# GpSimd's products ahead from the second group on, its pair additions from the third, and the order of ScalarE's copies and gates' exponential

## The chip, the cores and the metric

The kernel runs on one core of one Trainium2 chip. The metric is the device time of one execution in microseconds (us), the median of several runs. Engines are named as in the profile: PE is TensorE (PEld its weight loads), DVE is VectorE, ACT is ScalarE, POOL is GpSimd, SP is the engine whose queue issues nearly all transfers.

## The reference, cut to what matters

All arithmetic is float32; 16 x 512 = 8192 tokens of 128 numbers each.

```python
xn = layernorm(x)
q, k, v = xn @ w_q + b_q, xn @ w_k + b_k, xn @ w_v + b_v     # 16 heads of 8
scores = einsum('bhsd,bhskd->bhsk', q, k_win) / sqrt(8)      # window of 7 tokens, -3 to +3
attn = softmax(where(valid, scores, -inf))
attention = einsum('bhsk,bhskd->bhsd', attn, v_win) @ w_o + b_o
top_gates, top_idx = top_k(xn @ Wg.T + bg, 2)                # 8 experts
gates = softmax(top_gates)
h = gelu(einsum('nd,erd->enr', xn, W1), approximate=False)   # rank 64 per expert
experts = sum over the two chosen of gates * 2 * (h @ W2)
out = x + attention + experts
```

## The kernel before, in words

Each of the 128 partitions holds 64 consecutive tokens. They are worked off in 8 groups of 8 tokens a partition, each group in two halves h = 0, 1 of 4 tokens. There is no planner: every engine has its program written out by hand, in a block of its own, and the engines meet by semaphores only. A first part (group 0 and the start of the later ones) is written out, then `body(t)` runs for t = 1 to 7 on each engine, unrolled. It is a software pipeline. In `body(t)` the attention of group t is computed, the experts' hidden values of group t+1, the projections of group t+2 and the normalisation and transposition of group t+3; the last sums of group t-1 are finished. "Iteration t" is `body(t)`.

The steps that the change and the prediction touch:

- DVE `products(t, h)` (L885, instruction at L903) multiplies q, in a PSUM bank `qbank[h]`, with the keys in `KV` for the places of the window, into `prod[h]`, for each token and place 128 products. Where `by_pool(t)` is 2, DVE makes only the last 5 of the 7 places (128x2560 in place of 128x3584), and POOL makes the first 2 ahead of time in `products_ahead(t)` (L485, instruction at L496, one of 128x1024 per half) into `ahead[h]`, which are places of `KV` that are not in use. `by_pool` is 2 from `AHEAD_FROM` on.
- Scores: half 0 is summed over the 8 numbers of a head by PE (`scores_T`, L1172, through ACT's copy L662, and `scores`, L1182), with a rest by DVE L925; half 1 by DVE's `scores` (L911, and L916 for the places made ahead). Softmax follows on DVE and ACT (L948 to L1020).
- DVE `weighted(t, h)` (L969) multiplies the probabilities in PSUM with the values in `KV`, into `prod[h]`, 7 places of 128x512, and signals `s_pv`.
- PE `attention_out(t, h)` adds the 7 places by transposing matmuls that accumulate in `chain[h]`: 28 matmuls, 7 for each of 4 tokens (L1234). For `PAIR_FROM <= t < PAIR_TO` POOL first adds place 1 to place 0 in `pair(t, h)` (L470, 128x512); PE then does 20 matmuls of places 2 to 6 (L1254), waits for the pair, and does 4 more (L1258). DVE's `products(t+1, h)` waits for that sum (`s_oT`), since it overwrites `prod[h]`. `pair(t, 0)` is the last step of POOL's `body(t)`; `pair(t, 1)` is in `body(t+1)`, inside `gated(t+1, 0)`, ahead of its fourth multiplication.
- POOL `gated(t, h)` (L482) multiplies the hidden values of group t with the gates spread over the partitions, four instructions of 128x512 a half. `weigh(t+1)` (L448, L463) makes the gates of the next group from the exponential `g_exp`; from iteration 2 on it stands between the two halves of `gated`. Then come `result` (L439), which adds the attention and the experts' output of group t-1 to `X`, `products_ahead(t+1)`, `scale_group(t+4)` (L392) and `pair(t, 0)`.
- The gates' way: POOL `weigh` -> PE transposes them (`gates_T`, L1230; PE's `project` of group t+2 is queued behind) -> ACT copies (`gates_in`) -> SP writes them to DRAM (L351) and reads them back to all partitions in four transfers (L360) into `spread_gates`. There is one such buffer: SP waits until the previous group's `gated` is done, and ahead of that stands `store(n-2)`, which waits for POOL's `result`.
- ACT `gate_exp(t+1)` (L657, with a table load) and `transposed_in(t+2)` (L576), which copies the transposed x out of PSUM as a high part `x_hi`; DVE's `low_part(t+2)` (L850) needs that copy and stands between its two `products`. ACT's `q_in(t, 1)` (L639) stands just ahead of both.
- PE `experts_out(t, h)` (L1190, L1193) waits for `gated(t, h)`.

Of the kernel before, what the change touches and what calls it, by code (L numbers as in the profile page):

```python
# [7 lines left out]
HEADS, HEAD_DIM = 16, 8  # L8
# [16 lines left out]
GROUPS = PER // GROUP  # L25
HALF = GROUP // 2
# [5 lines left out]
PLACES = K0 + SLOTS  # L32
HALO_HALVES = ((0, HALF), (HALF, HALO))
HD = HALF * DIM
# [21 lines left out]

NORM_STEPS = 10
EARLY = 5
PAIR_FROM, PAIR_TO = 1, 6
AHEAD = 2  # L60
AHEAD_FROM = 2
VAR_STEPS = 5
TOP_STEPS = 4
GATE_STEPS = 5
# [15 lines left out]
def past(n, least):  # L80

    return not isinstance(n, int) or n >= least


def active(n):

    return not isinstance(n, int) or 0 <= n < GROUPS


def projected(n, j):  # L90

    return n * GROUP + j + 1


def attention_and_experts(nc, x, w_proj, b_proj, w1, wo, bo, w2, const, out):
# [6 lines left out]
    with ExitStack() as ctx:  # L102
        def sb(name, shape, dt=f32):
            return ctx.enter_context(nc.sbuf_tensor(name, shape, dt))
# [9 lines left out]
        KV = sb("KV", [P, PLACES, DIM])  # L114
# [11 lines left out]
        def row_buffers(name, count):  # L126
# [10 lines left out]
        prod = [sb(f"prod{h}", [P, WINDOW, HD]) for h in range(2)]  # L137
# [22 lines left out]
        gates_dram = nc.dram_tensor("gates_dram", (EXPERTS, GROUP * P), f32, kind="Internal").ap()  # L160


        ahead = [KV[:, AHEAD * HALF * h:AHEAD * HALF * (h + 1), :].rearrange("p (k j) n -> p k (j n)", k=AHEAD)
                 for h in range(2)]

        early_at = [0, 0]

# [125 lines left out]
        def windows(place, first):  # L293

            a = KV[:, bass.ds(first + place, HALF), :]
            return bass.AP(a.tensor, a.offset, [list(a.ap[0]), [DIM, WINDOW], [1, HD]])

        def by_pool(t):

            return AHEAD if t >= AHEAD_FROM else 0  # L300

        def aheads(t, h):

            return 2 * (t - AHEAD_FROM) + h + 1

        def spread(a, *dims):

            return bass.AP(a.tensor, a.offset, [list(a.ap[0]), *map(list, dims)])
# [72 lines left out]
        def _(pool):  # L381
# [43 lines left out]
            def inverse_root(i, rows, a, b):  # L425

                pool.wait_ge(s_var, VAR_STEPS * (i + 1))
                rstd = rows[3]
                nc.gpsimd.tensor_tensor(rstd[:, a:b], rstd[:, a:b], minus_half[:, 0:b - a], ALU.pow)\  # L429
                    .then_inc(s_pow, 1)  # L430
# [11 lines left out]
            def weigh(n):  # L442

                step = [0]

                def op(out, in0, in1, alu):
                    step[0] += 1
                    nc.gpsimd.tensor_tensor(out, in0, in1, alu).then_inc(s_weigh, 1)  # L448
                    pool.wait_ge(s_weigh, GATE_STEPS * n + step[0])

                def by_token(a):
                    return spread(a, [EXPERTS, GROUP], [1, EXPERTS])

                pool.wait_ge(s_gexp, n + 1)
                op(g_first[:], g_exp[:], minus_one, ALU.subtract)
                op(g_first[:], g_first[:], minus_one, ALU.pow)
                op(g_second[:], g_exp[:], g_first[:], ALU.mult)
                pool.wait_ge(s_top, TOP_STEPS * (n + 1))
                for sel, weight in ((g_sel1, g_first), (g_sel2, g_second)):
                    op(by_token(sel[:]), by_token(sel[:]), spread(weight[:, 0:1], [1, GROUP], [0, EXPERTS]), ALU.mult)  # L460
                if past(n, 1):
                    pool.wait_ge(s_gT, n)
                nc.gpsimd.tensor_tensor(spread(gates[:, 0:1], [1, GROUP], [GROUP, EXPERTS]), by_token(g_sel1[:]),  # L463
                                        by_token(g_sel2[:]), ALU.add).then_inc(s_gate, 1)
                assert step[0] == GATE_STEPS
# [19 lines left out]
            def products_ahead(n):  # L485

                pool.wait_ge(s_qkv_sb, projected(n, GROUP - 1))
                for h in range(2):
                    if n == AHEAD_FROM:
                        pool.wait_ge(s_q, 4)  # L490
                    elif h == 0:
                        pool.wait_ge(s_scT, n)
                    else:
                        pool.wait_ge(s_score[1], n)
                    slot = n * GROUP + h * HALF
                    nc.gpsimd.tensor_tensor(ahead[h][:], spread(KV[:, slot, 0:1], [0, AHEAD], [1, HD]),  # L496
                                            spread(windows(K0, slot), [DIM, AHEAD], [1, HD]),
                                            ALU.mult).then_inc(s_ahead, 1)

            def body(t):  # L500
# [7 lines left out]
                for h in range(2):  # L508
                    result(t - 1, h)
                if AHEAD_FROM <= t + 1 < GROUPS:  # L510
                    products_ahead(t + 1)
# [22 lines left out]
            gated(0, 0)  # L534
            gated(0, 1)
            weigh(1)
            inverse_root(6, group_rows, 0, GROUP)
            for t in range(1, GROUPS):
                body(t)
# [3 lines left out]
        def _(act):  # L543
# [27 lines left out]
            def transposed_in(n, b, halves=range(2)):  # L571

                for h in halves:
                    act.wait_ge(s_xT, 2 * n + h + 1)
                    rows = slice(h * HALF, (h + 1) * HALF)
                    act.activation(x_hi[b][:, rows, :], turned(n)[h][:], ACT.Copy).then_inc(s_xraw, 1)  # L576
# [70 lines left out]
            def attention_in(t, h):  # L647
                act.wait_ge(s_oT, 2 * t + h + 1)
                if past(t, 1):
                    act.wait_ge(s_res, 2 * t + h - 1)  # L650
                act.activation(oT_sb[h][:], chain[h][:], ACT.Copy).then_inc(s_oT_sb, 1)  # L651
# [21 lines left out]
                act.activation(y_sb[h][:], ybank[h][:], ACT.Copy).then_inc(s_y_sb, 1)  # L673

            def body(t, odd):
                if active(t + 1):
                    gate_exp(t + 1)
                if active(t + 2):
                    transposed_in(t + 2, odd)
                attention_in(t - 1, 1)  # L680
                output_in(t - 1, 0)
                scores_in(t)
                output_in(t - 1, 1)
                if active(t + 1):
                    gates_in(t + 1)
                if active(t + 2):
                    group_in(t + 2, range(0, 5))
                elif t + 2 == GROUPS:
                    halo_end_in()
                exponentials(t, 0)  # L690
                if active(t + 2):
                    group_in(t + 2, (5,))
                exponentials(t, 1)
                if active(t + 2):
                    group_in(t + 2, (6, 7))
                if active(t + 3):
                    normalise(t + 3)
                if active(t + 1):
                    hidden(t + 1, range(0, 3))
                    q_in(t + 1, 0)  # L700
                    hidden(t + 1, range(3, 6))
                if active(t + 1):
                    attention_in(t, 0)
                    hidden(t + 1, (6, 7))
                    q_in(t + 1, 1)
# [50 lines left out]
        def _(dve):  # L756
# [150 lines left out]
            def scores(t):  # L907

                dve.wait_ge(s_qk, 2 * t + 2)
                n = by_pool(t) * HW  # L910
                last = nc.vector.tensor_reduce(qbank[1][:, n:HALF * WH],  # L911
                                               spread(prod[1][:, by_pool(t), 0:1],
                                                      [HEAD_DIM, HALF * WH - n], [1, HEAD_DIM]), AX, ALU.add)
                if n:
                    dve.wait_ge(s_ahead, aheads(t, 1))
                    last = nc.vector.tensor_reduce(qbank[1][:, 0:n],  # L916
                                                   spread(ahead[1][:, 0, 0:1], [HEAD_DIM, n], [1, HEAD_DIM]),
                                                   AX, ALU.add)
                last.then_inc(s_score[1], 1)

# [173 lines left out]
        def _(pe):  # L1094
# [61 lines left out]
            def scores_T(t):  # L1156

                if past(t, 1):
                    pe.wait_ge(s_oT_sb, 2 * t - 1)
                else:  # L1160
                    pe.wait_ge(s_gT_sb, 1)
                early = by_pool(t) * HW // P
                if early:
                    pe.wait_ge(s_ahead, aheads(t, 0))
                for c in range(TURNED[t]):
                    if c == early:
                        pe.wait_ge(s_qk, 2 * t + 1)
                    src = ahead[0] if c < early else prod[0]
                    first = src[:, c * P // HW:c * P // HW + 1, 0:1]
                    for d in range(HEAD_DIM):  # L1170
                        p = bass.AP(first.tensor, first.offset + d, [list(first.ap[0]), [HEAD_DIM, P]])
                        last = nc.tensor.matmul(chain[0][:, c * P:(c + 1) * P], p, ident,  # L1172
                                                is_transpose=True, start=d == 0, stop=d == HEAD_DIM - 1)
                last.then_inc(s_scT, 1)
# [235 lines left out]
```

## Time and profile before

| | us |
|---|---|
| median of 3 runs | 272.67 |
| lowest, highest | 271.93, 273.15 |
| the profiled execution's own time | 273.14 |
| its span | 271.3 |
| outside the span | 1.84 |

All durations below come from the profiled execution. Times of rows are from the start of its span. The granted TensorE clock is full in all 40 slices of the span. A row of a timeline gives the start, the time from the start of the first to the end of the last instruction, the engine, the line, what is written and read, how many instructions are merged, and in brackets the engine's idle time just before with what ended it. Overlaps of successive instructions make a row some 0.05 us longer than the step it takes.

### The profile page before, as it was taken

The numbers are of one execution on the slowest core, as the hardware profiler recorded it, in microseconds if no ns is written. First come the engines' busy times: TensorE is split into PE (matmuls) and PEld (weight loads), VectorE is DVE, ScalarE is ACT, GpSimd is POOL, SyncE is SP. The second block draws the span as 40 slices with busy tenths as digits, with TensorE's granted clock in tenths as the row PEclk, the third lists the DMA queues.
The fourth block names the chain that finished last, engine by engine and source line by source line (L and its number), as shares of the span: only waits on it lengthen the run. The fifth ranks groups of instructions, "written<-read, shape, count | busy, mean of one in ns | idle before, by whom it ended". The sixth has DMA issues, their size and how long they took to land.

```text
span 271.3 us, 5126 instructions
## 1 busy us (share of the span) xinstructions
PE 250.5 (92%) x1816; PEld 230.3 (85%) x1816; DVE 246.0 (91%) x516; ACT 168.0 (62%) x444; POOL 185.1 (68%) x196
## 2 busy tenths in 40 slices
PE   3988988889999789999999999999999989999995
PEld 3576878778999669998999889988998889899985
DVE  4979989999999968999799999997999879979993
ACT  1499986885459474876578675967564634444111
POOL 2634219902799979997999699919994599639400
PEclk9999999999999999999999999999999999999999
DMA  7655493005912670059004920285027700491102
GB/s 234 200 156 156 117 203 78 0 0 87 206 26 85 152 157 2 30 148 210 8 4 129 213 51 0 85 200 110 5 82 157 155 0 2 146 226 23 76 4 77
DMA packets 13399, 27.12 MB, mean 100 GB/s; under 512 B 1079, under 2 KB 2750, under 8 KB 13374
## 3 DMA queue, kind: packets, MB, share of 16 engines
q1 hardware_dynamic: 12940, 26.15, 40.1%
q10 hardware_dynamic: 434, 0.65, 0.7%
q8 instruction: 14, 0.23, 0.4%
q14 instruction: 11, 0.09, 0.1%
HBM read 22.34 MB, written 4.46 MB: 99 GB/s over the span
## 4 chain that ended last, share of the span: by engine, by line
PE 23%; POOL 21%; DVE 21%; DMA 19%; ACT 9%; issue 4%; SPq 2%; POOLq 0%; ACTq 0%; DVEq 0%
DMA spread_gates<-gates_dram 14%; POOL hid L482 13%; PE ybank L1193 5%; PE front L1217 4%; DMA gates_dram<-gT 4%; PE chain L1234 3%; DVE qbank L911 3%; DVE prod L969 3%; POOL X L439 3%; PE front L1124 2%; DVE prod L903 2%; POOL g_first L448 2%; POOL prod L470 2%; ACT hid L622 2%; PE chain L1217 2%
## 5 line engine op out<-in xcount | busy, mean ns | idle before, releaser
L482 POOL TENSOR_TENSOR hid<-hid,spread_gates 128x512 f32<-128x512 f32 x64 | 80.3, 1286 | 22.4 <-DMA spread_gates<-gates_dram 20.4
L969 DVE TENSOR_TENSOR prod<-qbank,KV 128x3584 f32<-128x3584 f32 (+2 forms) x19 | 62.1, 3292 | 0.0
L1193 PEld LDWEIGHTS ybank<-w_sb,hid 128*128 128x128 f32 x512 | 59.7, 192 | 0.7
L1193 PE MATMUL ybank<-w_sb,hid 128*128 128x128 f32 x512 | 59.7, 275 | 0.0
L903 DVE TENSOR_TENSOR prod<-qbank,KV 128x2560 f32<-128x2560 f32 (+1 forms) x16 | 49.4, 3085 | 6.5 <-PE chain L1258 5.0
L622 ACT ACTIVATE hid<-front 128x512 f32<-128x512 f32 x48 | 27.5, 594 | 11.8 <-PE front L1217 9.6
L496 POOL TENSOR_TENSOR KV<-KV 128x1024 f32<-128x1024 f32 x12 | 28.3, 2386 | 0.0
L429 POOL TENSOR_TENSOR group_rstd<-group_rstd,const_sb 128x8 f32<-128x8 f32 (+1 forms) x6 | 8.6, 1433 | 24.3 <-DVE group_rstd L790 24.3
L911 DVE TENSOR_REDUCE qbank<-prod 128x320 f32<-128x2560 f32 (+1 forms) x8 | 24.7, 3093 | 0.2
L1254 PE MATMUL chain<-const_sb,prod 128*128 128x128 f32 x200 | 23.5, 273 | 0.0
L1254 PEld LDWEIGHTS chain<-const_sb,prod 128*128 128x128 f32 x200 | 22.3, 140 | 0.8
L1217 PE MATMUL front<-x_hi,w_lo 128*128 128x512 f32 x48 | 20.7, 431 | 1.6 <-ACT logit L612 1.0
L651 ACT ACTIVATE oT_sb<-chain 128x512 f32<-128x512 f32 x14 | 8.4, 600 | 19.4 <-PE chain L1258 12.4
L1124 PE MATMUL front<-wp_lo,x_hi 128*128 128x392 f32 x48 | 17.1, 357 | 3.0 <-DVE x_lo L850 1.7
L606 ACT ACTIVATE KV<-front 128x256 f32<-128x256 f32 x48 | 18.7, 389 | 1.4 <-PE front L1124 1.4
L645 ACT ACTIVATE qbank<-qbank 128x448 f32<-128x448 f32 x16 | 8.4, 528 | 17.7 <-DVE qbank L954 17.3
L559 ACT ACTIVATE xn<-X,group_shift,group_rstd 128x127 f32<-128x127 f32 x48 | 19.1, 513 | 0.0
L1217 PE MATMUL front<-x_hi,w_hi 128*128 128x512 f32 x48 | 19.0, 395 | 0.0
L1217 PE MATMUL front<-x_lo,w_hi 128*128 128x512 f32 x48 | 18.9, 394 | 0.0
L439 POOL TENSOR_TENSOR X<-X,oT_sb 128x512 f32<-128x512 f32 x14 | 17.6, 1285 | 0.0
L1172 PE MATMUL chain<-const_sb,prod 128*128 128x128 f32 x144 | 17.4, 275 | 0.0
L1172 PEld LDWEIGHTS chain<-const_sb,prod 128*128 128x128 f32 x144 | 16.8, 193 | 0.1
(163 smaller groups left out, 592.9 us busy)
## 6 DMA issues: line engine op xcount, KB each, us to landing
spread_gates<-gates_dram SPq DMA_DIRECT2D x32, 512.0 KB, 9.2
X<-in_x_dram SPq DMA_DIRECT2D x7, 512.0 KB, 3.4
out_dram<-X SPq DMA_DIRECT2D x7, 512.0 KB, 2.8
X<-in_x_dram SPq DMA_DIRECT2D x2, 256.0 KB, 3.9
out_dram<-X SPq DMA_DIRECT2D x2, 256.0 KB, 2.0
prod<-in_x_dram SPq DMA_DIRECT2D x2, 168.0 KB, 4.8
prod<-in_w_dram ACTq DMA_DIRECT2D x1, 256.0 KB, 5.1
w_sb<-in_w_dram SPq DMA_DIRECT2D x1, 256.0 KB, 4.1
```

What stands on the lines that cost most here:

```text
L439: nc.gpsimd.tensor_tensor(xs, xs, y_sb[h][:].rearrange("p (j n) -> p j n", j=HALF), ALU.add).then_inc(s_res, 1)
L482: nc.gpsimd.tensor_tensor(hid[:, i, :], hid[:, i, :], spread_gates[:, m, h * HD:(h + 1) * HD], ALU.mult).then_inc(s_hidg, 1)
L496: nc.gpsimd.tensor_tensor(ahead[h][:], spread(KV[:, slot, 0:1], [0, AHEAD], [1, HD]), spread(windows(K0, slot), [DIM, AHEAD], [1, HD]), AL ...
L622: act.activation(hid[:, i, :], rounds[i % 3][:], ACT.Gelu).then_inc(s_hid, 1)
L903: nc.vector.tensor_tensor(prod[h][:, k:WINDOW, :], spread(qbank[h][:, 0:1], [0, WINDOW - k], [1, HD]), spread(windows(K0, slot + k), [DIM, ...
L911: last = nc.vector.tensor_reduce(qbank[1][:, n:HALF * WH], spread(prod[1][:, by_pool(t), 0:1], [HEAD_DIM, HALF * WH - n], [1, HEAD_DIM]), ...
L969: return nc.vector.tensor_tensor(spread(prod[h][:, 0, first * DIM:first * DIM + 1], [HD, WINDOW], [HEAD_DIM, pairs], [1, HEAD_DIM]), sprea ...
L1124: last = nc.tensor.matmul(bank[:, 0:width], a, b[:, 0:width], start=i == 0, stop=i == 2)
L1172: last = nc.tensor.matmul(chain[0][:, c * P:(c + 1) * P], p, ident, is_transpose=True, start=d == 0, stop=d == HEAD_DIM - 1)
L1193: last = nc.tensor.matmul(ybank[h][:, j * DIM:(j + 1) * DIM], hid[:, h * CHUNKS + m, j * P:(j + 1) * P], w2_sb[:, m, :], start=False, stop ...
L1217: last = nc.tensor.matmul(rounds[i % 3][:], a[:, m * P:(m + 1) * P], c[:, h * HALF:(h + 1) * HALF, :], start=a is w1_lo, stop=a is w1_hi a ...
L1254: nc.tensor.matmul(chain[h][:, j * P:(j + 1) * P], prod[h][:, k, j * DIM:(j + 1) * DIM], ident, is_transpose=True, start=j == 0 and k == 2 ...
```

## The change

GpSimd's first `products_ahead` is that of group 1, put behind `weigh(1)` in the part ahead of the loop, into a place of its own at the end of `KV` (the places that later groups use still hold queries of group 1 then). The pair additions of group 1 are dropped: PE adds all 7 places there. On ScalarE, from iteration 2 on, the two copies `transposed_in(t+2)` stand ahead of `gate_exp(t+1)`, not behind it.

```diff
-PAIR_FROM, PAIR_TO = 1, 6
+TURN_FIRST = 2
+PAIR_FROM, PAIR_TO = 2, 6
 AHEAD = 2
-AHEAD_FROM = 2
+AHEAD_FROM = 1
...
-        ahead = [KV[:, AHEAD * HALF * h:AHEAD * HALF * (h + 1), :].rearrange("p (k j) n -> p k (j n)", k=AHEAD)
-                 for h in range(2)]
+        def ahead(t, h):
+
+            first = AHEAD * HALF * h + (0 if t > AHEAD_FROM else PLACES - 2 * AHEAD * HALF)
+            return KV[:, first:first + AHEAD * HALF, :].rearrange("p (k j) n -> p k (j n)", k=AHEAD)
...
                 for h in range(2):
-                    if n == AHEAD_FROM:
+                    if n == AHEAD_FROM + 1:
                         pool.wait_ge(s_q, 4)
-                    elif h == 0:
+                    elif n > AHEAD_FROM and h == 0:
                         pool.wait_ge(s_scT, n)
-                    else:
+                    elif n > AHEAD_FROM:
                         pool.wait_ge(s_score[1], n)
                     slot = n * GROUP + h * HALF
-                    nc.gpsimd.tensor_tensor(ahead[h][:], ...
+                    nc.gpsimd.tensor_tensor(ahead(n, h), ...
...
             weigh(1)
+            products_ahead(1)
             inverse_root(6, group_rows, 0, GROUP)
...
             def body(t, odd):
-                if active(t + 1):
+                if t < TURN_FIRST:
                     gate_exp(t + 1)
                 if active(t + 2):
                     transposed_in(t + 2, odd)
+                if TURN_FIRST <= t < GROUPS - 1:
+                    gate_exp(t + 1)
                 attention_in(t - 1, 1)
```

DVE's `scores` and PE's `scores_T` read `ahead(t, h)` in place of `ahead[h]`.

## Rows read from the trace of the kernel before

**Rows 1.** The page, part 1: busy time, share of the span, instructions.

```profile
PE 250.5 (92%) x1816; PEld 230.3 (85%) x1816; DVE 246.0 (91%) x516; ACT 168.0 (62%) x444; POOL 185.1 (68%) x196
```

**Rows 2.** The page, part 4: the chain that ended last, shares by engine.

```profile
PE 23%; POOL 21%; DVE 21%; DMA 19%; ACT 9%; issue 4%; SPq 2%; POOLq 0%; ACTq 0%; DVEq 0%
```

**Rows 3.** That chain in order of time, pieces from 171 to 228 us.

```profile
171.73 0.34 SPq L365
175.70 7.58 DMA spread_gates<-gates_dram
183.45 3.77 POOL hid L482 x3
200.50 0.34 SPq L365
204.08 9.00 DMA spread_gates<-gates_dram
213.24 3.77 POOL hid L482 x3
227.77 0.50 PE ybank L1190
```

**Rows 4.** Windows: busy time of each engine in iteration 3.

```profile
126.51:156.58 30.07, 29.92 (x219) 27.74 (x218) 28.42 (x55) 21.71 (x57) 27.06 (x33) 1.00 0.45 100
```

**Rows 5.** Timeline of POOL, iterations 1 to 4.

```profile
85.07 4.77 POOL L496 TENSOR_TENSOR KV<-KV 128x1024 f32<-128x1024 f32 x2
...
96.96 3.76 POOL L482 TENSOR_TENSOR hid<-hid,spread_gates 128x512 f32<-128x512 f32 x3 [1.81 <-DMA spread_gates<-gates_dram]
100.67 1.27 POOL L470 TENSOR_TENSOR prod<-prod 128x512 f32<-128x512 f32 x1
101.89 1.28 POOL L482 TENSOR_TENSOR hid<-hid,spread_gates 128x512 f32<-128x512 f32 x1
...
106.18 0.33 POOL L463 TENSOR_TENSOR gates<-g_sel 128x64 f32<-128x64 f32 x1
...
129.29 1.27 POOL L470 TENSOR_TENSOR prod<-prod 128x512 f32<-128x512 f32 x1
...
131.77 0.19 POOL L448 TENSOR_TENSOR g_first<-g_exp,const_sb 128x8 f32<-128x8 f32 x1
...
151.28 1.29 POOL L470 TENSOR_TENSOR prod<-prod 128x512 f32<-128x512 f32 x1
```

**Rows 6.** Timeline of PE, iterations 1 to 6.

```profile
95.20 0.65 PE L1258 MATMUL chain<-const_sb,prod 128*128 128x128 f32 x4 [2.03 <-POOL prod L470]
...
102.00 0.66 PE L1258 MATMUL chain<-const_sb,prod 128*128 128x128 f32 x4 [1.14 <-POOL prod L470]
...
107.25 0.27 PE L1230 MATMUL chain<-const_sb,gates 128*128 128x128 f32 x1
...
131.10 0.60 PE L1258 MATMUL chain<-const_sb,prod 128*128 128x128 f32 x4
...
218.28 0.66 PE L1258 MATMUL chain<-const_sb,prod 128*128 128x128 f32 x4 [1.23 <-POOL prod L470]
```

**Rows 7.** Timeline of DVE, iterations 0 to 3.

```profile
58.58 0.16 DVE L876 TENSOR_TENSOR g_dif<-g_sorted 128x8 f32<-128x8 f32 x1
...
65.05 3.88 DVE L903 TENSOR_TENSOR prod<-qbank,KV 128x3584 f32<-128x3584 f32 x1
...
85.03 3.88 DVE L969 TENSOR_TENSOR prod<-qbank,KV 128x3584 f32<-128x3584 f32 x1
...
95.89 2.82 DVE L903 TENSOR_TENSOR prod<-qbank,KV 128x2560 f32<-128x2560 f32 x1 [0.87 <-PE chain L1258]
...
151.60 1.00 DVE L876 TENSOR_TENSOR g_dif<-g_sorted 128x8 f32<-128x8 f32 x1
```

**Rows 8.** Timeline of ACT, start of iteration 3.

```profile
130.11 0.21 ACT L657 ACTIVATE g_exp<-g_dif 128x8 f32<-128x8 f32 x1
130.23 1.07 ACT L576 ACTIVATE x_hi<-front 128x512 fp32r<-128x512 f32 x2
```

More of the change, by code:

```diff
@@ L488, in products_ahead @@
                 for h in range(2):
-                    if n == AHEAD_FROM:
+                    if n == AHEAD_FROM + 1:
                         pool.wait_ge(s_q, 4)
-                    elif h == 0:
+                    elif n > AHEAD_FROM and h == 0:
                         pool.wait_ge(s_scT, n)
-                    else:
+                    elif n > AHEAD_FROM:
                         pool.wait_ge(s_score[1], n)
                     slot = n * GROUP + h * HALF
-                    nc.gpsimd.tensor_tensor(ahead[h][:], spread(KV[:, slot, 0:1], [0, AHEAD], [1, HD]),
+                    nc.gpsimd.tensor_tensor(ahead(n, h), spread(KV[:, slot, 0:1], [0, AHEAD], [1, HD]),
                                             spread(windows(K0, slot), [DIM, AHEAD], [1, HD]),
@@ L916, in scores @@
                     last = nc.vector.tensor_reduce(qbank[1][:, 0:n],
-                                                   spread(ahead[1][:, 0, 0:1], [HEAD_DIM, n], [1, HEAD_DIM]),
+                                                   spread(ahead(t, 1)[:, 0, 0:1], [HEAD_DIM, n], [1, HEAD_DIM]),
                                                    AX, ALU.add)
@@ L1167, in scores_T @@
                         pe.wait_ge(s_qk, 2 * t + 1)
-                    src = ahead[0] if c < early else prod[0]
+                    src = ahead(t, 0) if c < early else prod[0]
                     first = src[:, c * P // HW:c * P // HW + 1, 0:1]
```

## The prediction

> **What bounds the kernel now.** I read the page's busy shares first. PE is busy 92% of the span and DVE 91%, POOL only 68% [rows 1]; by shares alone one would work on PE and DVE. Then the chain that ended last: PE, POOL, DVE and DMA have about a fifth each [rows 2], so no one engine sets the end; something passes between them. The chain in order of time says what. In each late iteration it goes from POOL's `result` to SP's store, the write and the reading back of the gates, and POOL's first three `gated` multiplications of the next group [rows 3]. From 183.45 to 213.24 one turn took 29.79 us, and the last turn ends in PE's `experts_out(6, 1)` at 227.77, from which PE's and DVE's work to the end is fixed. This loop (I call it the gates' loop) exists since there is one `spread_gates`: the gates of a group cannot be fetched before the last multiplication of the group before and the two `result` behind it, and nothing but idle time lies between on POOL until they land.
>
> PE has a cycle of its own, nearly as long: in iteration 3 it is busy 29.92 of 30.07 us [rows 4]. So there are two cycles side by side, and the later one sets the end. Where they touch, POOL's timeline and PE's timeline are read together. `pair(2, 1)` ends at 129.29 + 1.27 = 130.56 and PE asks for it at 131.10, 0.54 later; `pair(5, 1)` is late and PE stands 1.23 us for it at 218.28 [rows 5, 6]. PE lost 0.54 of slack and 1.23 more over three iterations, since the gates' loop had one slow transfer (9.00 us against 7.58) [rows 3].
>
> **The pair additions of group 1.** This is the part that counts. `pair(1, 1)` stands inside the gates' loop: the first three multiplications start at 96.96, when the gates of group 2 land, the pair takes 100.67 to 101.89, and only then comes the fourth and `weigh(3)` at 103.13 [rows 5]. Without it everything behind in the loop moves up by the step between starts, 101.89 - 100.67 = 1.22, with its own duration 1.24 to 1.27; I take 1.24. The landing at 96.96 itself does not move: it hangs on `gated(1, 1)`, `result(0, 1)` and the transfers, none of which the change touches. `pair(1, 0)` goes too, but behind it POOL waits 1.81 for a DMA [rows 5]: worth nothing on POOL.
>
> On PE the two waits for the pairs of group 1 go, 2.03 and 1.14, together 3.17 [rows 6]. In return PE does 4 more matmuls a half; four take 0.60 to 0.66 with the end of the last, so at most 1.3 for eight. PE comes 1.9 or more (up to some 2.3, if the end of the last is counted once only) earlier to `gates_T(3)`, which ran at 107.25 [rows 6], so at 105.0 to 105.35. `weigh(3)` now ends at 106.18 + 0.33 - 1.24 = 105.27 [rows 5]. PE thus comes away about 1.9 to 1.95 earlier, with a short new wait for POOL where there was 0.7 of slack; `project(4)` and the rest of PE's program is queued behind. In the next iteration `pair(2, 1)` ends at 130.56 - 1.24 = 129.32, and PE would ask for it at 131.10 - 1.95 = 129.15: it waits about 0.2, and is 1.8 ahead of before. It keeps that until POOL is late again: at 218.28 the pair of group 5 sets PE, and at 227.77 POOL's `gated(6, 1)` does. There POOL's 1.24 rules.
>
> **Products ahead for group 1.** DVE's two `products(1, h)` fall from 3.88 to 2.82 each [rows 7], 2.1 in all. Its two sums of scores then cost as much as the one they replace (2.83 and 1.22 steps against 3.9: I count nothing). DVE's gain is not all kept: `low_part(3)` waits for copies of ACT that stand still in this iteration, and `products(1, 1)` for PE's sum; I get some 1.5 at the scores of group 1. But what does it buy? `products(2, 0)` started at 95.89, set by PE's L1258, after 0.87 of idle [rows 7]; and every request of PE for a result of `weighted` in iterations 1 and 2 came two us or more after DVE had it. So the part is off the path: 0 us, between 0 and the 0.87 that DVE no longer idles. Should the cover go, that is if pairs did not hold DVE, it would be worth up to 1.5.
>
> POOL pays 4.77 us for the two [rows 5], in a stretch from 54.25 to 61.41 where it has nothing else: hidden. The consumers ask for them after 70, so no new wait.
>
> One thing speaks against it. DVE's `g_dif` at 58.58 takes 0.16, but the same instruction at 151.60 took 1.00 and ended when POOL's pair, 151.28 to 152.57, ended [rows 5, 7]. The long `weighted` product at 85.03 took its usual 3.88 beside POOL's products ahead at 85.07 [rows 5, 7]. So small DVE instructions with two inputs in SBUF are held, the large ones (one input in PSUM) are not. POOL's new products run to about 59.0 and hold `g_dif(2)` for some 0.4; that pushes `shift_row(6)` to about 68.2, into POOL's power of 1.64 us in `weigh(2)`, and the 1.5 of DVE's gain may shrink to 0.2. On the path this is 0 as well; its bound is 0.4 to 2. The Trainium skill, SBUF — State Buffer, section "Who interferes with whom", says that DVE with two SBUF inputs and a GpSimd instruction that reads SBUF take the same port pair by an exclusive lock, for the whole instruction. The trace agrees, by the 1.00 against the 0.16; were the long products subject to it too, DVE would lose up to 4.77 in iteration 0.
>
> **The order on ACT.** The two copies come 1.3 to 1.6 earlier relative to `q_in`, past a table load and `g_exp`. DVE idled for them some 1.5 an iteration, but `products(t, 1)` behind needs PE's sum, which comes at nearly the same time: DVE gains 0.3 or so, in slack: 0 on the path. No table load is added: the same functions change places. The exponential pays: in iteration 3 `g_exp` ended at 130.32 and then comes 1.07 later, 131.4 [rows 8], against `weigh(4)`, which started at 131.77 [rows 5] and now wants to start at 130.53. ACT follows PE, and is 1.8 earlier itself: 129.6, in time by 0.9. I count 0; its bound is the 0.9 by which it would be late if ACT did not move.
>
> **The sum.** -1.24 (gates' loop) + 0 + 0, against the profiled execution's 273.14: 271.90. That execution is 0.47 above the median of the runs; from 272.67 the same step gives **271.4**.
>
> **Rivals.**
> - *PE's cycle sets the end.* If the transfers take the usual time, PE has no 1.23 wait at 218.28, and then it is PE's 1.8 to 1.95 that reaches the end. For it: at the contact of iteration 3 PE came last [rows 5, 6], and the median is below the profiled run. Against: with POOL's gain smaller than PE's, the slack of 0.54 turns to waits. It gives 272.67 - 1.9 = 270.8.
> - *No gain.* The gates are asked for earlier but land no earlier, as transfers vary from 7.58 to 9.00 [rows 3], or another wait of the loop takes the place. POOL waited for the DMA, not for ACT or DVE, so little speaks for it: 272.7.
> - *Slower: the exponential comes late.* One mechanism: `gate_exp` is queued behind waits for PE's transposes; `weigh` waits for it inside the gates' loop, and what it loses is passed on. Four iterations (2 to 5) at 1.07 are 4.3, less 1.24: 272.67 + 3.0 = 275.7 in full. It decides from where ACT fails to move up by 0.9, and to be slower by over 0.5% 2.6 of the 4.3 must reach the loop. The slack of 0.9 speaks against it.
> - *The change of products ahead does nothing at all*, as argued; it is part of the forecast, so no case of its own.
>
> **Chances.** Below 0.5%, 1.36 us, a measurement of this kernel can hardly tell from no change. Forecast 0.50 (its own range 270.9 to 271.9), PE's cycle 0.25, no gain 0.16, slower 0.06, others 0.03. Faster by over 0.5% means under 271.31: all of PE's case and some 0.4 of the forecast's half, 0.45. Slower: 0.07. Within: 0.48. The range goes from a little under PE's case, 270.4, to no gain, 272.8.
>
> **What would show it.** Right: in POOL's timeline the fourth multiplication of group 2 directly behind the third, `gated(3, 0)` about 1.2 earlier (124.3) and so on to `experts_out(6, 1)` near 226.5; PE's L1234 in iteration 1 without a wait, L1230 near 105.3 with a short wait for POOL's gates; `products(1, h)` at 2.82 and no earlier work of PE from it; `g_exp` behind the copies with `weigh` not waiting. Wrong: `weigh` waiting for `g_exp` in iterations 3 to 5; spreads that take as much longer as they start earlier; PE without contact to POOL after iteration 2, then the end is 1.8 or more earlier; or a landing at 96.96 that moved.

## The result, and the profile after

| | before | after |
|---|---|---|
| median of 20 runs each, taken side by side | 272.71 us | 269.78 us |
| lowest, highest | 270.22, 273.46 | 268.63, 271.43 |
| profiled execution: own time, span | 273.14, 271.3 | 269.89, 268.1 |
| ratio | | 0.9917, interval 0.9898 to 0.9937 |

The kernel is faster by 0.8%: 2.3 us by the ratio (272.71 x 0.0083), between 1.7 and 2.8. The medians alone lie 2.9 us apart. The forecast step was 1.24 us, a ratio of 0.9955, outside that interval; the rival "PE's cycle sets the end", 1.9 us or 0.993, lies inside. A second series on another chip gave 0.9933 for the same kernel (below), 0.9909 to 0.9958, which does not exclude the 0.9955. So the size is some 1.8 to 2.3 us.

In `after` the functions stand three to six lines lower: L482 is L485, L470 is L473, L903 is L909, L1230 is L1236, L1234 is L1240, L1258 is L1264.

The page's busy shares and the shares of the chain that ended last, after:

```profile
PE 252.6 (94%) x1824; PEld 232.4 (87%) x1824; DVE 243.7 (91%) x517; ACT 167.8 (63%) x444; POOL 187.1 (70%) x196
...
PE 71%; DVE 17%; ACT 9%; DMA 1%; issue 1%; ACTq 0%; DVEq 0%
```

The second line answers to [rows 2]. POOL, 21% before, is gone from the chain, and DMA is down from 19% to 1%: in this execution PE's own cycle sets the end from about 55 us to its sum at 215.13, and mostly DVE's work the rest.

PE's timeline after, iterations 1 to 6, the rows that answer to [rows 6]:

```profile
91.63 3.22 PE L1240 MATMUL chain<-const_sb,prod 128*128 128x128 f32 x28
...
97.50 3.22 PE L1240 MATMUL chain<-const_sb,prod 128*128 128x128 f32 x28
...
105.34 0.27 PE L1236 MATMUL chain<-const_sb,gates 128*128 128x128 f32 x1
...
134.45 0.27 PE L1236 MATMUL chain<-const_sb,gates 128*128 128x128 f32 x1
...
192.66 0.27 PE L1236 MATMUL chain<-const_sb,gates 128*128 128x128 f32 x1
...
215.13 0.60 PE L1264 MATMUL chain<-const_sb,prod 128*128 128x128 f32 x4
...
220.33 0.27 PE L1236 MATMUL chain<-const_sb,gates 128*128 128x128 f32 x1
```

The sums of group 1 are 28 matmuls without a stop, and no row has an idle time for POOL: neither `gates_T(3)` at 105.34, where I expected a short wait, nor the pair of group 5 at 215.13, where PE had stood 1.23 before. From one `gates_T` to the next it is 29.11 us, against 29.07 before; only the last turn, from 192.66 to 220.33, is shorter, 27.67.

POOL's timeline after, answering to [rows 5]:

```profile
96.50 5.00 POOL L485 TENSOR_TENSOR hid<-hid,spread_gates 128x512 f32<-128x512 f32 x4 [2.65 <-DMA spread_gates<-gates_dram]
...
104.48 0.33 POOL L466 TENSOR_TENSOR gates<-g_sel 128x64 f32<-128x64 f32 x1
...
123.94 3.78 POOL L485 TENSOR_TENSOR hid<-hid,spread_gates 128x512 f32<-128x512 f32 x3 [1.71 <-DMA spread_gates<-gates_dram]
...
187.74 0.20 POOL L451 TENSOR_TENSOR g_first<-g_exp,const_sb 128x8 f32<-128x8 f32 x1 [0.56 <-ACT g_exp L661]
...
209.82 3.78 POOL L485 TENSOR_TENSOR hid<-hid,spread_gates 128x512 f32<-128x512 f32 x3 [3.42 <-ACT hid L626]
```

The four multiplications of group 2 follow each other. The gates of group 6 were in at 213.24 before [rows 3] and at 209.82 now: 3.42 earlier, not 1.24. (The wait there is put down to ACT, whose first hidden values had been there since about 206; it was for the transfer.) In iteration 5 `weigh` now waits 0.56 for the exponential.

DVE's timeline after, answering to [rows 7]; the whole of this execution was 1.2 us late from the first part on (last section):

```profile
59.82 0.34 DVE L882 TENSOR_TENSOR g_dif<-g_sorted 128x8 f32<-128x8 f32 x1
...
66.35 2.81 DVE L909 TENSOR_TENSOR prod<-qbank,KV 128x2560 f32<-128x2560 f32 x1
69.08 0.16 DVE L803 SCALAR_TENSOR_TENSOR group_shift<-group_mean,group_rstd 128x8 f32<-128x8 f32 x1
...
94.89 2.83 DVE L909 TENSOR_TENSOR prod<-qbank,KV 128x2560 f32<-128x2560 f32 x1 [0.20 <-PE chain L1240]
...
97.92 1.29 DVE L856 TENSOR_TENSOR x_lo<-front,x_hi 128x512 fp32r<-128x512 f32 x2 [0.21 <-ACT x_hi L580]
...
100.75 2.83 DVE L909 TENSOR_TENSOR prod<-qbank,KV 128x2560 f32<-128x2560 f32 x1 [1.54 <-PE chain L1240]
```

`products(1, 0)` takes 2.81 as forecast. In iteration 2 of the kernel before, the same two steps were these:

```profile
100.43 1.29 DVE L850 TENSOR_TENSOR x_lo<-front,x_hi 128x512 fp32r<-128x512 f32 x2 [1.72 <-ACT x_hi L576]
...
102.69 2.83 DVE L903 TENSOR_TENSOR prod<-qbank,KV 128x2560 f32<-128x2560 f32 x1 [0.97 <-PE chain L1258]
```

The idle time for `x_hi` fell from 1.72 to 0.21, and the one for PE's sum right behind it rose from 0.97 to 1.54. With the order alone changed (below) the first is gone and the second is 2.37. `products(2, 1)` starts by PE's sum either way, so what ACT's order saves is waited for there.

### The profile page after: what moved, and what is told of

Its sections match the earlier page's. It is cut to its first block, busy times and chain, and to the rows that moved or that the text cites. A ratio compares the mean times of both kernels' runs of the same rounds, so it can differ in the third digit from the quotient of the medians.

```text
span 268.1 us, 5144 instructions
## 1 busy us (share of the span) xinstructions
PE 252.6 (94%) x1824; PEld 232.4 (87%) x1824; DVE 243.7 (91%) x517; ACT 167.8 (63%) x444; POOL 187.1 (70%) x196
## 4 chain that ended last, share of the span: by engine, by line
PE 71%; DVE 17%; ACT 9%; DMA 1%; issue 1%; ACTq 0%; DVEq 0%
PE ybank L1199 15%; PE front L1223 10%; PE chain L1240 8%; PE front L1130 7%; PE chain L1260 7%; PE chain L1178 5%; DVE qbank L917 4%; PE ybank L1271 3%; PE chain L1223 3%; DVE prod L975 3%; PE chain L1130 3%; DVE prod L909 2%; PE front L1115 2%; ACT hid L626 2%; DVE qbank L960 1%; DMA const_sb<-in_const_dram 1%
## 5 line engine op out<-in xcount | busy, mean ns | idle before, releaser
L485 POOL TENSOR_TENSOR hid<-hid,spread_gates 128x512 f32<-128x512 f32 x64 | 80.2, 1287 | 20.3 <-DMA spread_gates<-gates_dram 16.8
L909 DVE TENSOR_TENSOR prod<-qbank,KV 128x2560 f32<-128x2560 f32 (+1 forms) x16 | 47.3, 2955 | 8.9 <-PE chain L1264 5.7
L626 ACT ACTIVATE hid<-front 128x512 f32<-128x512 f32 x48 | 27.5, 594 | 13.4 <-PE front L1223 11.2
L499 POOL TENSOR_TENSOR KV<-KV 128x1024 f32<-128x1024 f32 x14 | 33.0, 2381 | 0.0
L917 DVE TENSOR_REDUCE qbank<-prod 128x320 f32<-128x2560 f32 (+1 forms) x8 | 23.7, 2960 | 0.2
L1240 PE MATMUL chain<-const_sb,prod 128*128 128x128 f32 x189 | 22.1, 273 | 1.1 <-ACT gT L632 0.7
L1240 PEld LDWEIGHTS chain<-const_sb,prod 128*128 128x128 f32 x189 | 20.8, 141 | 2.4 <-ACT gT L632 1.1
```

What stands on the lines that cost most here:

```text
L485: nc.gpsimd.tensor_tensor(hid[:, i, :], hid[:, i, :], spread_gates[:, m, h * HD:(h + 1) * HD], ALU.mult).then_inc(s_hidg, 1)
L499: nc.gpsimd.tensor_tensor(ahead(n, h), spread(KV[:, slot, 0:1], [0, AHEAD], [1, HD]), spread(windows(K0, slot), [DIM, AHEAD], [1, HD]), AL ...
L626: act.activation(hid[:, i, :], rounds[i % 3][:], ACT.Gelu).then_inc(s_hid, 1)
L909: nc.vector.tensor_tensor(prod[h][:, k:WINDOW, :], spread(qbank[h][:, 0:1], [0, WINDOW - k], [1, HD]), spread(windows(K0, slot + k), [DIM, ...
L917: last = nc.vector.tensor_reduce(qbank[1][:, n:HALF * WH], spread(prod[1][:, by_pool(t), 0:1], [HEAD_DIM, HALF * WH - n], [1, HEAD_DIM]), ...
L1240: last = nc.tensor.matmul(bank[:, j * P:(j + 1) * P], prod[h][:, k, j * DIM:(j + 1) * DIM], ident, is_transpose=True, start=k == 0, stop=k ...
```

## The experiments

All ratios are against the kernel before, run in turn with it on the same chip. The kernels of one letter (a, b, c) shared a chip, and the changed kernel ran once more beside the a kernels only; b and c are held against its ratios from other chips. Theory P says that PE's cycle sets the end, G the gates' loop, C that the two run side by side and each counts in part.

**The parts alone.** The kernel before with one part of the change each, beside the whole.

```diff
# whole:   PAIR_FROM = 2, AHEAD_FROM = 1, TURN_FIRST = 2
# a2:      PAIR_FROM = 2, AHEAD_FROM = 2, order as before
# a3:      PAIR_FROM = 1, AHEAD_FROM = 1, order as before
# a4:      PAIR_FROM = 1, AHEAD_FROM = 2, TURN_FIRST = 2
```

> The changed kernel itself, beside its parts on the same chip. Theory P (PE's cycle sets the end since the pairs of group 1 are gone; the gain is the two waits of 2.03 and 1.14 us less the eight extra matmuls, plus what PE had stood later for the pair of group 5): 2.3 to 3 us below the kernel before. Theory G (the gates' loop sets it, as forecast): 1.24 us below.

> Only the pair additions of group 1 are dropped; products ahead from the third group and ScalarE's order as before. Theory P: all of the gain, as the whole change (2.3 to 3 us), since the other parts lie in slack. Theory G: 1.24 us. A third theory, that products ahead bring part of the gain now that no pair holds VectorE: 1 us less gain than the whole change.

> Only the products ahead of group 1. Theories P and G: 0 us within the noise, since products(2, 0) stands for PE's sum with the pair. VectorE's first iteration ends its softmax about 1 us earlier and then idles as much longer. Third theory: up to 1 us faster.

> Only ScalarE's order. Theories P and G: 0 us, or up to 0.5 us slower in the iterations in which POOL's weigh now waits for the exponential (it ended 1.07 us later against a slack of 1.4 us in iteration 3). VectorE's idle time for x_hi, 1.5 to 1.7 us an iteration, falls to under 0.5, and its idle time for PE's sum grows.

| | ratio | interval | median us |
|---|---|---|---|
| whole change | 0.9933 | 0.9909 to 0.9958 | 270.72 |
| pairs only | 0.9918 | 0.9887 to 0.9950 | 270.49 |
| products ahead only | 1.0013 | 0.9987 to 1.0039 | 272.49 |
| order only | 1.0017 | 0.9996 to 1.0038 | 272.60 |

All of the gain is the pairs; the other two parts are nothing that can be measured, as forecast. The third theory falls. Of P and G neither had the size: P's 2.3 to 3 us did not come in the whole change (1.8, between 1.1 and 2.5), and G's 1.24 (0.9954) lies inside the whole change's interval but outside that of pairs only, 2.2 us.

What the pairs give is read at PE's waits for POOL. Order only, where the pairs of group 1 stay:

```profile
94.12 0.65 PE L1263 MATMUL chain<-const_sb,prod 128*128 128x128 f32 x4 [1.16 <-POOL prod L473]
100.85 0.66 PE L1263 MATMUL chain<-const_sb,prod 128*128 128x128 f32 x4 [1.09 <-POOL prod L473]
...
216.61 0.66 PE L1263 MATMUL chain<-const_sb,prod 128*128 128x128 f32 x4 [0.55 <-POOL prod L473]
```

Pairs only, at `gates_T(3)`:

```profile
105.75 0.33 PE L1235 MATMUL chain<-const_sb,gates 128*128 128x128 f32 x1 [0.39 <-POOL gates L466]
```

The whole change once more, at the pair of group 5:

```profile
216.13 0.66 PE L1264 MATMUL chain<-const_sb,prod 128*128 128x128 f32 x4 [0.30 <-POOL prod L473]
```

So both contacts of which the prediction spoke are real, but small: 0.39 at the first, 0.30 at the last, and none of either in the first profile of the changed kernel. The wait at the last was 1.23 in the profile of before, but 0.39 and 0.55 in the two part kernels that keep those pairs: the 1.23 belonged to one execution.

**Each half of the pairs put back.** `PAIRS` lists the halves that POOL pairs.

```diff
-                    if h == 0 and m == CHUNKS - 1 and PAIR_FROM < n <= PAIR_TO:
+                    if h == 0 and m == CHUNKS - 1 and (n - 1, 1) in PAIRS:
...
# b1: PAIRS = [(1, 0)] + both halves of groups 2 to 5
# b2: PAIRS = [(1, 1)] + both halves of groups 2 to 5
```

> The changed kernel with pair(1, 0) put back, which stands outside the gates' loop. Theory P (PE's cycle): PE waits for it again, about 1.2 to 2 us, less four matmuls of 0.44 together; the gain against the kernel before falls from about 2 us to about 1. Theory G (the gates' loop): nothing is lost. Theory C (both cycles run side by side; each alone hides most of the other): under 1 us is lost.

> The changed kernel with pair(1, 1) put back inside the gates' loop. It costs POOL 1.24 us of the loop and PE a wait of about 2 us for it. P: 1.5 to 2 us of the gain is lost. G: 1.24 is lost. C: nearly all is lost, as both cycles are set back, PE by the wait and POOL by the addition.

b1: 0.9965 (0.9944 to 0.9987), 271.18 us. b2: 1.0016 (0.9991 to 1.0040), 272.64 us. Against 0.9933 of the whole change, pair(1, 0) costs 0.9 us (the intervals overlap; with that of 0.9917 b1's does not) and pair(1, 1) 2.3, the whole gain. (b2's profiled execution took 276.15 us, 3.5 above the median, so no rows are taken from it.) That speaks against G: the first of these pairs lies outside the gates' loop, and the second costs more than its 1.24 by these estimates. The two costs do not add up: with pair(1, 1) in place, b2 has nothing left of the gain although pair(1, 0) is out. PE's timeline of b1 has the wait:

```profile
94.74 0.66 PE L1265 MATMUL chain<-const_sb,prod 128*128 128x128 f32 x4 [1.84 <-POOL prod L474]
```

The wait cost PE more than its length. The granted TensorE clock was still 1.00 from 95 to 96, and then 0.50 (1.2 of 2.4 GHz) for over 3 us; here are the windows of 97 to 98 and 98 to 99, the clock third from the end:

```profile
97.00:98.00 1.00, 1.00 (x5) 0.69 (x5) 1.00 (x1) 0.71 (x2) 1.00 (x2) 0.50 1.05 240
98.00:99.00 1.00, 1.00 (x6) 1.00 (x6) 0.33 (x2) 0.89 (x2) 1.00 (x2) 0.50 1.04 199
```

From the end of that sum to `gates_T(3)` PE took 11.91 us (95.15 to 107.06), against 10.73 in the changed kernel (94.61 to 105.34). Not every wait does this: after the 2.03 us of the kernel before, the clock stayed at 1.00. Nor does the clock explain the gain: in the executions of the a series with a mean granted clock of 0.999 or more, the mean time is 272.47 us before and 270.44 with the whole change.

**One delay on each side.** b3 adds to POOL, b4 to PE.

```diff
# b3, in gated(n, h), before the fourth multiplication of group 2
+                    if n == 2 and h == 0 and m == CHUNKS - 1:
+                        nc.gpsimd.tensor_tensor(spare[:], spread_gates[:, 0, 0:HD], spread_gates[:, 0, 0:HD], ALU.add)
# b4, in gates_T(n)
+                if n == 3:
+                    for _ in range(12):
+                        nc.tensor.transpose(chain[0][:, 0:P], ident, ident)
```

> The changed kernel with one more addition of POOL (128x512, some 1.25 us, into a spare tile that nobody reads) where pair(1, 1) had stood, with no one waiting for it. P: about 0.7 us slower than the changed kernel at the most, from the transposition of the gates. G: 1.24 us slower. C: between, about 1.

> The changed kernel with 12 more transposing matmuls on PE in iteration 2 (1.3 us at 0.11 each, overwritten by the next one). P: 1.3 us slower than the changed kernel. G: 0 us. C: between, about 0.8.

b3: 0.9966 (0.9940 to 0.9992), 270.67 us; b4: 0.9971 (0.9954 to 0.9988), 271.31 us. Against 0.9933 that is 0.9 and 1.0 us, but both intervals overlap with that of 0.9933 (not with that of 0.9917), so neither size is settled. It fits C best. G, by which b4 costs nothing, fits worst; P, with up to 0.7 and 1.3, is not excluded. In b3 PE stands for POOL just where the prediction put the contact:

```profile
105.14 0.33 PE L1239 MATMUL chain<-const_sb,gates 128*128 128x128 f32 x1 [0.76 <-POOL gates L467]
```

**More taken out of the gates' loop, and out of PE.** c1 drops the pairs of the second halves of groups 2 to 5 as well; c2 relieves PE; c3 does both.

```diff
# c1: PAIRS = [(t, 0) for t in range(2, 6)]
# c2: TURNED = (3, 3, 2, 3, 2, 3, 3, 3)
# c3: both
```

> The changed kernel without the pair additions of the second halves of groups 2 to 5 either; those stand inside the gates' loop. POOL's loop gets 1.24 us shorter in each of four turns, PE gets four more matmuls (0.44 us) in each. P (PE's cycle has no slack left): up to 4 times 0.44 = 1.8 us slower than the changed kernel, less what PE had waited for POOL (0 to 0.7). G (the gates' loop sets the end): up to 5 us faster. C (side by side): 1 to 1.5 us slower.

> The changed kernel with 2 blocks instead of 3 of group 2's and group 4's scores made by PE: nine transposing matmuls fewer in iterations 2 and 4 (1.0 us of PE each), 128 sums more for VectorE (1.1 us each), which stands idle 1.1 to 1.5 us there. P: 1 to 2 us faster than the changed kernel. G: 0. C: 0.5 to 1 faster, then PE waits for POOL.

> Both: PE relieved by 1.0 us in iterations 2 and 4 and burdened by 0.44 in 2 to 5, POOL's loop shorter by 1.24 in four turns. P: between 0.2 slower and 0.5 faster than the changed kernel. C: 0.3 us faster to the same. G: up to 5 us faster.

c1: 0.9950 (0.9926 to 0.9973), 271.01 us. c2: 0.9952 (0.9924 to 0.9981), 271.42 us. c3: 0.9911 (0.9876 to 0.9946), 270.27 us. None can be told from the changed kernel's 0.9917 and 0.9933.

Four times 1.24 us left the gates' loop in c1, and nothing was gained. That alone does not refute G, since PE got four matmuls more in each turn. c3 is the cleaner test: there PE's load is about the same as in the changed kernel (2.0 us less, 1.8 more), and of up to 5 us that G promises nothing is seen either. POOL's timeline of c1 says where the time went:

```profile
128.56 0.20 POOL L452 TENSOR_TENSOR g_first<-g_exp,const_sb 128x8 f32<-128x8 f32 x1 [0.68 <-ACT g_exp L662]
...
158.08 0.20 POOL L452 TENSOR_TENSOR g_first<-g_exp,const_sb 128x8 f32<-128x8 f32 x1 [1.93 <-ACT g_exp L662]
...
187.64 0.20 POOL L452 TENSOR_TENSOR g_first<-g_exp,const_sb 128x8 f32<-128x8 f32 x1 [1.68 <-ACT g_exp L662]
...
216.19 0.20 POOL L452 TENSOR_TENSOR g_first<-g_exp,const_sb 128x8 f32<-128x8 f32 x1 [1.54 <-ACT g_exp L662]
```

`weigh` stands for the exponential, which ACT makes after PE's sums, hidden values and transposes. So in this kernel the gates' loop does not run ahead of PE. Up to 1.07 us of each wait may be the price of ACT's new order, under which all c kernels ran; with the old order c1 was not run. PE's rows in c1 show the price of the four further matmuls, 29.56 us a turn against 29.11, and no wait for POOL:

```profile
104.33 0.33 PE L1237 MATMUL chain<-const_sb,gates 128*128 128x128 f32 x1
...
133.89 0.27 PE L1237 MATMUL chain<-const_sb,gates 128*128 128x128 f32 x1
...
163.45 0.27 PE L1237 MATMUL chain<-const_sb,gates 128*128 128x128 f32 x1
```

c2 gave none of the 1 to 2 us of P nor the 0.5 to 1 of C. With PE's turns shortened, it stands for POOL instead:

```profile
186.34 0.66 PE L1264 MATMUL chain<-const_sb,prod 128*128 128x128 f32 x4 [0.52 <-POOL prod L473]
...
216.49 0.66 PE L1264 MATMUL chain<-const_sb,prod 128*128 128x128 f32 x4 [2.24 <-POOL prod L473]
```

The longer wait has a slow transfer behind it: the gates of group 6 came 13.2 us after POOL's `result`, against 11.3 in the changed kernel. And here too the clock fell behind the wait, to 0.50 from 218 to 220: from this sum to `gates_T(7)` PE took 6.91 us, against 5.20 in the changed kernel. So this one profile does not stand for the kernel, and what c2 gives without such a turn is not settled.

**An earlier start of PE.**

```diff
+            pe.wait_ge(s_zero, 3)
+            for _ in range(24):
+                nc.tensor.matmul(chain[0][:, 0:P], ones_r[:], ones_r[:], start=True, stop=True)
             pe.wait_ge(s_const, 16)
```

> The changed kernel with 24 matmuls of ones ahead of the wait for the constants, so that PE is at work from about 2 us on and not from 4.5. The first part took 1.2 us more in some executions (the one-row matmuls of L1308 936 ns against 577, the transposes of L1115 426 against 286) at a granted clock of 1.00. If what PE did just before decides this, the transposes take 286 ns in this one and the kernel is 0.5 to 1.2 us faster than the changed one. If not, it is the same.

c4: 1.0153 (1.0104 to 1.0201), 276.78 us, 4.2 slower than before. The expectation failed. PE's first rows show part of it: the 24 matmuls took 5.4 us, 225 ns each, so PE's real work began 2.4 us later than in the changed kernel (at 4.54 there).

```profile
1.73 5.38 PE L1299 MATMUL chain<-ones_r 128*128 128x128 f32 x24 [1.73 <-DVE ones_r L765]
6.91 2.78 PE L1305 MATMUL chain<-const_sb 128*128 128x128 f32 x12
```

But the transposes of group 0 behind took 280 ns each, and at `gates_T(1)` PE was level with the changed kernel's first profile (61.69 against 61.31). The rest was lost later, in SP's rows. These are the write of the gates and their reading back, in iteration 2 of c4:

```profile
114.35 0.48 SPq L354 DMA_DIRECT2D gates_dram<-gT  x1
118.75 3.39 SPq L363 DMA_DIRECT2D spread_gates<-gates_dram  x4
```

The same pair in the changed kernel:

```profile
112.75 0.48 SPq L354 DMA_DIRECT2D gates_dram<-gT  x1
115.22 3.90 SPq L363 DMA_DIRECT2D spread_gates<-gates_dram  x4
```

4.40 us from the one to the other, against 2.47; it came twice in that execution (again at 204.28). PE then stood for POOL, 2.26 us at 132.82 and 1.58 at 222.14. Behind the first of these waits the clock was at 0.50 again:

```profile
135.00:136.00 1.00, 1.00 (x7) 1.00 (x6) 1.00 (x1) 0.46 (x1) 0.92 (x2) 0.50 0.00 0
```

From that sum to `gates_T(4)` PE took 6.90 us, against 5.22 in the changed kernel. The two turns with slow writes make up some 6 of the 7.1 us by which `gates_T(7)` came later than in the changed kernel (227.39 against 220.33). Why the writes were slow stays open; c3 had one such write too (170.85 to 175.29), and all six executions of c4 took over 275 us, while one alone has rows.

## Why the prediction was right and wrong, step by step

The sign was right. The range holds the result only just: 272.67 x 0.9917 is 270.4, its lower edge, and the median of 269.78 lies below it. Of the likeliest case the size was off: 1.24 us forecast, 1.8 to 2.3 measured. So the range was met by the rival that it took in, not by the forecast's own mechanism.

- *Which part counts.* Right: pairs only 0.9918, the other two 1.0013 and 1.0017.
- *PE's gain in iterations 1 and 2, 1.9 to 1.95.* About right. From `gates_T(1)` to `gates_T(3)` it was 47.16, 46.29 and 45.82 us in the three profiles with both pairs (before, products ahead only, order only), mean 46.4, and 44.03, 44.32 and 44.60 without (the changed kernel twice, pairs only), mean 44.3: 2.1 us, with single profiles 1.2 to 3.1 apart. The cap by `weigh(3)` that I worked out bites in some executions, 0.39 in pairs only.
- *"It keeps that until POOL is late again ... There POOL's 1.24 rules."* This is the step that failed. I took the 1.23 us that PE stood for `pair(5, 1)` as a property of the kernel. In the other profiles with both pairs it was 0.39 and 0.55, after the change 0 and 0.30. The sign that I had named for this came: no contact to POOL after iteration 2 in the first profile, and `experts_out(6, 1)` at 224.36, 3.4 before the 227.77 of the kernel before. I also put the contact down to one slow transfer alone. It lies where it does because PE's turn there is 1.44 shorter, 27.67 against 29.11 (before, with the wait of 1.23 in it, it was 29.11): no group's eight transposes (1.34 us at 184.08) are left to do. A slow transfer only adds to that. PE's share therefore reaches the end nearly whole. The term of the sum should have been PE's 2.1, less some tenths.
- *The gates' loop gains 1.24.* Too small, too: from `gated(2, 0)` to `gated(6, 0)` it took 116.3, 115.4 and 115.8 us in the three with both pairs, and 113.3, 113.7 and 113.5 in the three without, 2.3 less. 1.24 is the addition; about 1 us more comes from shorter waits for the transfers. Three profiles a side do not tell whether that is chance, and nothing explains it: open.
- *Two cycles side by side.* Right, and more tightly bound than I saw: `weigh` takes ACT's exponential, which follows PE, and `pair` takes DVE's products, which also follow PE. c1 shows the first of these. PE's own turn is 29.07 us, from one `gates_T` to the next; the 30.07 of [rows 4] is a window cut at DVE's products.
- *Products ahead off the path, and the port.* Right in the main. `g_dif` took 0.34 beside POOL's products against 0.16, and ended with them. The further loss for `shift_row(6)`, for which I allowed 1.3 us, did not come: it ran at 69.08 in 0.16, just ahead of POOL's power. The Trainium skill, SBUF — State Buffer, section "Who interferes with whom", has an exclusive lock for DVE instructions with two inputs in SBUF beside a GpSimd one that reads SBUF. By the 0.34 this case's trace agrees again; `shift_row` was done before the power began, so it does not test it.
- *The exponential behind the copies.* It does come late, 0.56 us once in the changed kernel (iteration 5) and 0.7 to 1.9 in c1, so my "in time by 0.9", worked out for iteration 3, does not hold in every one. It costs nothing measurable while PE sets the end: order only 1.0017 (0.9996 to 1.0038).

## What to carry to other kernels

When two engines' cycles are within half a us of each other, much of a wait at their contact in one profile is a draw of the transfers in it, not a term of the sum: work the gain out for both cycles, and look in more than one execution before one of them is made to cap the other. Removing a wait on the fuller engine (PE, 94% busy) was worth most of its length (2.1 us at `gates_T(3)` for 2.25 to 3.17 of waits, with eight more matmuls done); taking further work off the emptier one, even inside its loop, was worth nothing that could be measured. And look at the granted clock behind a long wait: in three profiles the work behind one took another 1.2 to 1.7 us.

## What the runs showed of the hardware that was not expected

The first part of the program takes one of two times. PE's eight transposes of group 0 took 424 ns each in the changed kernel's first profile (L1115) and 286 in the one of before (L1109), at a granted clock of 1.00 in both, and the executions were then 1.2 us apart up to 61 us. Rows of PE from 7 to 14 us, after:

```profile
L1115 PE MATMUL ybank<-const_sb,xn 128*128 128x128 f32 x8 | 2.1, 424 | 0.0
```

The same transposes in b3:

```profile
L1118 PE MATMUL ybank<-const_sb,xn 128*128 128x128 f32 x8 | 1.3, 287 | 0.2 <-DVE xn L820 0.2
```

The long form came in both profiles of the changed kernel, in products ahead only, b4 and c3, the short one in before, order only, b1, b3, c1 and c2; pairs only lies between, at 379 ns. It is not bound to a part of the change, and what decides it was not found.

The transfers of the gates vary by more than what this change moves: from the end of POOL's `result` to the next `gated` 11.2 to 13.3 us in most turns, and 13.9 and 14.8 in single turns of c4 and c3.

A wait of PE can be followed by some 3 us at a granted clock of 0.50. It was so after the waits for POOL of 1.84 us (b1), 2.24 (c2) and 2.26 (c4), and not after that of 2.03 (before). In b1 it came a second time, from about 42 to 45 us, behind a wait of 1.66 us for DVE that a3, a4, b4, c2 and c3 have too (1.66 or 1.67) without the fall. So the same wait can go either way; what decides it is not shown.
